# Waiting for one buffer instead of all at the phase boundaries of a gated feed-forward layer

## The diff under test

Two waits of TensorE are split, both at phase boundaries. Before the gate tiles of a group, TensorE waited for all 32 x_sb instructions of the previous group; now it waits for 31 of them ahead of the first tile and for the 32nd ahead of the second tile. Before the down phase it waited for all 16 h_sb instructions of the group; now it waits for 15 ahead of the first slot (which reads only the first half of the tokens) and for the 16th ahead of the second slot. No instruction of any engine is added or removed but for these waits.

```diff
@@ -490,8 +490,6 @@
             for g in range(NG):
-                if g > 0:
-                    wt(t, "sVd", 32 * g)
                 PGx = PG if g == 0 else (PG0, PG1, PD0, PD1)
                 PUx = PU if g == 0 else (PU0, PU1, PM0, PM1)
                 dep = 2 if g == 0 else 4
@@ -500,6 +498,10 @@
                     for hh in range(2):
                         sg_i = 2 * m + hh
                         par = sg_i % dep
+                        if g > 0 and sg_i - 16 * g == 0:
+                            wt(t, "sVd", 32 * g - 1)
+                        if g > 0 and sg_i - 16 * g == 1:
+                            wt(t, "sVd", 32 * g)
                         if sg_i - 16 * g >= dep:
                             wt(t, "sVh", sg_i - dep + 1)
                         if hh == 0:
@@ -521,10 +523,12 @@
                 wt(t, "sdD", 32 * (g + 1))
-                wt(t, "sVh", 16 * (g + 1))
+                wt(t, "sVh", 16 * g + 15)
                 for c in range(KC):
                     for hh in range(2):
                         sl = 2 * c + hh
+                        if sl == 1:
+                            wt(t, "sVh", 16 * (g + 1))
                         if sl >= 4:
                             wt(t, "sVd", 32 * g + sl - 3)
                         for ml in range(GS):
```

## The computation

```python
def _L0_attn_ref(u, A_factors, W_b_rank, W_b_state, W_c_rank, W_c_model, D_vec):
    state = u @ W_b_rank @ W_b_state
    state = _apply_butterfly(state, A_factors)
    y = state @ W_c_rank @ W_c_model
    return y + D_vec * u

def _L0_ffn_ref(hidden_state, gate_w, gate_scale, up_w, up_scale, down_w, down_scale):
    Wg = _dequant(gate_w, gate_scale)      # (w - 128) * scale, I x H = 8192 x 2048
    Wu = _dequant(up_w, up_scale)
    Wd = _dequant(down_w, down_scale)      # H x I
    g = jnp.einsum('bsh,ih->bsi', hidden_state, Wg)
    u = jnp.einsum('bsh,ih->bsi', hidden_state, Wu)
    h = jax.nn.silu(g) * u
    return jnp.einsum('bsi,hi->bsh', h, Wd)

x = L0_attn_u                              # 1 x 8192 x 2048
x = x + _L0_attn_ref(_layernorm(x, axis=-1), ...)
x = x + _L0_ffn_ref(_layernorm(x, axis=-1), ...)
```

## The kernel as it stood

| | |
|---|---|
| median of 3 runs | 1649.29 us (1649.27 to 1649.65) |
| profiled execution, time | 1648.6 us |
| profiled execution, span | 1647.0 us (cores 1645.1 to 1647.0) |
| TensorE matmul busy | 1416.3 us, 86% |
| VectorE busy | 637.0 us, 39% |
| ScalarE busy | 153.0 us, 9% |
| GpSimd busy | 151.1 us, 9% |
| mean granted clock, each core | 0.944 to 0.946 |

### One profiled run, no edit

How to read it: one execution, slowest core, us unless ns; L and a number is a source line. 1 busy time by engine, 2 the same in 40 slices (tenths; PEclk the granted TensorE clock), 3 DMA queues, 4 the chain that set the end, 5 groups by cost and what they waited for, 6 DMA issues and landing times.

```text
span 1647.0 us, 15910 instructions; the slowest of 8 cores (1645.1 to 1647.0 us)
## 1 busy us (share of the span) xinstructions
PE 1416.3 (86%) x6386; PEld 624.7 (38%) x6386; DVE 637.0 (39%) x957; ACT 153.0 (9%) x194; POOL 151.1 (9%) x166
## 2 busy tenths in 40 slices
PE   0342364999999999999999999999999999999993
PEld 0110011444444444444444444444444444444441
DVE  0346927224522353234422442254225521552141
ACT  0221340110011001100110011000100010001100
POOL 6000000110011001100110011001100110011000
PEclk9965576999999999999999999999999999999996
DMA  9300001732083207321731274126412542245005
GB/s 256 66 1 0 0 0 26 153 77 51 1 177 76 44 12 158 76 48 26 154 77 38 40 148 82 26 52 129 92 35 52 110 96 52 51 92 114 0 0 204
DMA packets 31815, 119.13 MB, mean 72 GB/s; under 512 B 2752, under 2 KB 2848, under 8 KB 31744
## 3 DMA queue, kind: packets, MB, share of 16 engines
q0 software_dynamic: 27520, 101.35, 31.1%
q1 hardware_dynamic: 4224, 16.78, 3.1%
HBM read 59.98 MB, written 8.39 MB: 42 GB/s over the span
## 4 chain that ended last, share of the span: by engine, by line
PE 81%; DVE 1%; issue 0%; DVEq 0%
PE PG L512 15%; PE PU L518 15%; PE PD L531 13%; PE PG L531 13%; PE PM L518 12%; PE PD L512 12%; DVE h_sb L572 0%; DVE x_sb L592 0%; DVEq L93 0%
## 5 line engine op out<-in xcount | busy, mean ns | idle before, releaser
L512 PE MATMUL PG<-xln,wgbuf 128*128 128x512 bf16 x1152 | 263.3, 382 | 37.1 <-PEq L185 28.5
L518 PE MATMUL PU<-xln,wubuf 128*128 128x512 bf16 x1152 | 260.4, 379 | 0.0
L531 PE MATMUL PD<-h_sb,wd_grp 128*128 128x512 bf16 x1024 | 231.4, 379 | 8.6 <-DVE h_sb L572 8.6
L531 PE MATMUL PG<-h_sb,wd_grp 128*128 128x512 bf16 x1024 | 231.5, 379 | 0.0
L512 PE MATMUL PD<-xln,wgbuf 128*128 128x512 bf16 x896 | 202.5, 379 | 0.0
L518 PE MATMUL PM<-xln,wubuf 128*128 128x512 bf16 x896 | 202.5, 379 | 0.0
L512 PEld LDWEIGHTS PG<-xln,wgbuf 128*128 128x128 bf16 x1152 | 112.9, 98 | 178.1 <-issue 45.7
L572 DVE SCALAR_TENSOR_TENSOR h_sb<-PU,us_sb,sg_sb 128x512 bf16<-128x512 f32 x72 | 54.0, 750 | 318.9 <-PE PU L518 317.1
L518 PEld LDWEIGHTS PU<-xln,wubuf 128*128 128x128 bf16 x1152 | 112.6, 98 | 136.0
L572 DVE SCALAR_TENSOR_TENSOR h_sb<-PM,us_sb,sg_sb 128x512 bf16<-128x512 f32 x56 | 42.0, 751 | 296.0 <-PE PM L518 296.0
L531 PEld LDWEIGHTS PD<-h_sb,wd_grp 128*128 128x128 bf16 x1024 | 99.6, 98 | 131.2 <-issue 12.3
(11 more groups left out here) (125 smaller groups left out, 537.0 us busy)
## 6 DMA issues: line engine op xcount, KB each, us to landing
wgbuf<-wg_d POOLq DMA_DIRECT2D x64, 512.0 KB, 4.9
wubuf<-wu_d POOLq DMA_DIRECT2D x64, 512.0 KB, 6.9
wd_grp<-wd_d POOLq DMA_DIRECT2D x16, 2048.0 KB, 17.9
x_sb<-u_in SPq DMA_DIRECT2D x4, 2048.0 KB, 26.7
out_d<-x_sb SPq DMA_DIRECT2D x4, 2048.0 KB, 16.6
wbr_sb<-wbr_d POOLq DMA_DIRECT2D x1, 256.0 KB, 10.7
wcm_sb<-wcm_d POOLq DMA_DIRECT2D x1, 256.0 KB, 14.6
wbs_sb<-wbs_d POOLq DMA_DIRECT2D x1, 32.0 KB, 11.3
```

What stands on the lines that cost most here:

```text
L512: mm = t.matmul(PGx[par][:, :], wgbuf[:, (m % 4) * D + k * 128:(m % 4) * D + (k + 1) * 128], xln2[:, k * T + hh * 512:k * T + (hh + 1) * 512],
L518: mm = t.matmul(PUx[par][:, :], wubuf[:, (m % 4) * D + k * 128:(m % 4) * D + (k + 1) * 128], xln2[:, k * T + hh * 512:k * T + (hh + 1) * 512],
L531: mm = t.matmul(PDX[sl % 4][:, :], wd_grp[:, ml * D + c * 128:ml * D + (c + 1) * 128], h_sb[:, ml * T + hh * 512:ml * T + (hh + 1) * 512], ...
```

## Measured

Faster: a run takes 1.2% less time than it did.

The changed kernel takes 1629.3 us (median of five runs beside the kernel before, 1628.59 to 1630.29), against 1649.28 us for the kernel before. The ratio is 0.988, 95% interval 0.9865 to 0.9895: about 1.2% faster. All that follows is read from an execution of 1629.87 us (span 1628.3 us).

A forecast was written before the change was run, and what follows sets the result against it. TensorE was taken to bound the kernel, resting only at phase boundaries. Closing gaps of 8 x 1.24 + 7 x 1.39 = 19.6 us gave 1629.7 us; allowing for thin margins, 1630.2 us was predicted, range 1629.0 to 1634.0.

The forecast's parts named there:

- The sum of the prediction: TensorE's boundary gaps: 8 x 1.24 + 7 x 1.39 = 19.6 us saved; 1649.3 - 19.6 = 1629.7 us.
- The terms of the sum: TensorE's gaps, idle time plus slower restart: 8 of 1.24 us into down phases, 7 of 1.39 us into next groups.
- a slower restart: After a boundary gap, TensorE's sixteen matmuls take 3.61 us for 3.45; counted into each gap's cost besides idle time.
- The margins: Time to spare at the moved waits: 0.7 us into the down phase, 0.5 us into the next group.
- came a slot earlier: At the phase boundaries: what TensorE still awaits before the boundary was released one slot earlier; both gaps close.
- thin margins: At the moved waits: a sequencer needing the release early may partly miss 0.5 us margins; hence 1630.2 us taken, not 1629.7.
- The other side: Without pauses, TensorE's granted clock falls to about 0.98 over 1350 us, adding 27 us, about 1657 us; slower 0.02.

## Review

### Why the prediction was right

**The main cause.** TensorE stood still at 15 phase boundaries because it waited for all of VectorE's instructions where its next matmuls needed all but the last. Waiting for the last one a block of matmuls later closed all 15 gaps: the time fell from 1649.3 to 1629.3 us, and over 300 us in the feed-forward stage TensorE's matmuls went from 295.42 to 300.00 us busy. With only the wait before the down phase split the kernel took 1639.72 us, with only the wait before the next group split 1639.85 us, each beside 1649.69 us; 10.0 and 9.8 us add up to the whole gain. The sum of the prediction gave 1629.7 us and its forecast 1630.2 us; the five runs, 1628.59 to 1630.29 us, fit both.

**The terms of the sum** were 8 gaps of 1.24 us into a down phase, 9.9 us, and 7 gaps of 1.39 us into the next group, 9.7 us. Both hold, measured alone (10.0 and 9.8 us). The profile's rows of idle time before these matmuls, 8.6 and 8.5 us, would have said 17.1 us in place of 19.6. The times of the two parts, uncertain by 2.5 us each, cannot tell the two counts apart. The traces can: over a stretch with seven boundaries of each kind the parts took 8.7 and 9.6 us less than the kernel before, where the full gaps are 8.7 and 9.7 us and the idle times 7.5 and 8.5 us.

**A word of the prediction was wrong.** It called the extra 0.16 us a slower restart, because the first sixteen matmuls after a gap took 3.61 us and not 3.45 in the chain of work that ends last. No slow start is needed for that. One matmul lasts 0.379 us as the trace draws it (its start is recorded, its end is modelled), and in a stream one starts every 3.45 / 16 = 0.216 us. So the last matmul before a gap is drawn as busy 0.163 us past the moment at which the next one was due, and the idle row begins only there. A piece of sixteen in the stream is drawn from end to end, 16 x 0.216 = 3.45 us, and the first piece after a gap from its own start, 15 x 0.216 + 0.379 = 3.61 us. A gap costs its idle row and 0.163 us: 1.07 + 0.16 = 1.23 and 1.22 + 0.16 = 1.38 us.

The Trainium skill, "TensorE: Matmul & The Clock Gate", section "Single matmul latency", gives (398 + N) / 2.4 ns for one matmul at the full clock, 379 ns at 512 columns. The trace draws the same 379 ns, as a modelled end. The section "Back-to-back issue gap" of the Trainium skill's same page gives N / 2.4 + 2.5 ns from one isolated matmul to the next, 216 ns at 512 columns, and about 131 ns for each in a stream of weight loads and matmuls. This kernel is such a stream, and it measured 3.45 / 16 = 0.216 us: the first figure holds here, and the 131 ns does not. The Trainium skill, in the section "Step-by-step: what each phase is for" of that page, gives a reason why a stream is faster than single matmuls, that the drain of one matmul overlaps the filling of the next; no run here shows the drain itself.

**The margins were counted too wide, by the same 0.16 us.** The margin is the time between the release (VectorE's last instruction done and seen by TensorE) and the moment at which the matmuls ahead of the moved wait run out. The prediction gave it 0.7 us at the boundary into the down phase, where eight matmuls (1.73 us) stand ahead. In the kernel before, the release came 1.24 us after the next matmul was due, so the margin is 1.73 - 1.24 = 0.49 us. At the other boundary the gate tile needs the x_sb instruction before the last, which is 1.73 us earlier; the release of the last came 1.39 us late in the kernel before, so the margin there is 1.73 - 1.39 = 0.34 us rather than 0.5. Both were enough. (The prediction also said that what is still awaited ahead of the boundary came a slot earlier. Into the down phase it is a whole tile: VectorE's last two h_sb instructions start 6.16 + 0.75 = 6.9 us apart, so that wait is far from binding.) How much is enough was measured by moving the wait for the last h_sb instruction up into the first down slot: with 4, 5 and 6 matmuls ahead of it 0.38, 0.16 and 0.00 us were lost at a boundary. That is 1.24 us less 0.216 us for each matmul, down to zero, which it reaches between the fifth and the sixth; the changed kernel has eight ahead of that wait. The prediction had added 0.5 us to its sum in case thin margins cost something; nothing of the kind showed, since six matmuls already cost nothing, with 6 x 0.216 - 1.24 = 0.06 us to spare.

**The other side** was that the granted clock falls to about 0.98 when the pauses are gone. It did not show in the executions compared: 1.00 over 300 us without a pause. Whether a kernel without the pauses keeps its clock as often as one with them was not tested and stays open.

### What to carry to other kernels

Where a rotating set of buffers is handed from one phase to the next, wait for the buffer that the next block uses and leave the last one's wait to the block that needs it. At the boundary where this was measured, such a wait was free once the matmuls ahead of it, counted by their spacing (0.216 us each here), lasted as long as the whole gap did: five did not (1.08 of 1.24 us), six did (1.30 us). Take a gap's cost from the starts of equal pieces on either side of it and not from its idle row, which here was 0.16 us short at every gap, 2.5 us over the 15.

### What the hardware showed that was not expected

A loss of 0.16 us at each of eight boundaries, with the wait behind the fifth matmul, left no idle row on TensorE's matmuls at all: a matmul's drawn duration (0.379 us) hides any slip of the next one up to 0.163 us. It showed as a piece of 3.61 in place of 3.45 us in the chain and in the weight loads, which began at 551.85 us for a matmul due at 551.73. A weight load that came only 0.08 us ahead of the start at which its matmul was due cost nothing (the wait behind the sixth matmul), though weight load and matmul lie 0.2 us apart in the undisturbed stream.
